# A residual sum made in the PSUM bank by an identity product, and copied into X by ScalarE, in two self-attention passes

## What was changed

TensorE adds a second product to the output product's accumulation: the identity as stationary operand, and `xb` as moving one. The sum then is complete in `y_ps`. ScalarE copies it into X, between its copy of the turned rows and the exponential; VectorE's addition is gone, and its statistics wait for ScalarE's copy. The wait for `xb` moves from VectorE to TensorE.

```diff
@@ TensorE, stage 5
                     pe.wait_ge(s["oT"], t.nth())
                     if at(3).live:
                         pe.wait_ge(s["summed"], at(3).nth())
-                    mm(y_ps, oT[:, t.par, :], wo, start=True, stop=True).then_inc(s["y_ps"], 1)
+                    mm(y_ps, oT[:, t.par, :], wo, start=True, stop=False)
+                    pe.wait_ge(s["xb"], t.nth())
+                    mm(y_ps, ident, xb[:, t.par, :], start=False, stop=True).then_inc(s["y_ps"], 1)
@@ ScalarE
                 routing.act_turned(act, n, at(0))
+                t = at(5)
+                if t.live:
+                    act.wait_ge(s["y_ps"], t.nth())
+                    nc.scalar.activation(m.X[:, t.cols()], y_ps, ACT.Copy).then_inc(tail.x_new, 1)
                 t = at(3)
@@ VectorE
                 t = at(5)
                 if t.live:
-                    dve.wait_ge(s["y_ps"], t.nth())
-                    dve.wait_ge(s["xb"], t.nth())
-                    nc.vector.tensor_tensor(m.X[:, t.cols()], y_ps, xb[:, t.par, :], ALU.add).then_inc(tail.x_new, 1)
                     tail.keep(dve, t)
```

## The program it belongs to

```python
def _L0_attn_ref(x, ...):            # 16 heads of 8, relative positions
    ...
    out = jnp.einsum('bhij,bjhd->bihd', attn, val).reshape(b, s, d)
    out = out @ Wf + bf
    return out

def _L1_attn_ref(x, ...):            # 16 heads, 4 key heads, causal
    ...
    return x + s @ w_o

x = x + _L0_attn_ref(_layernorm(x), ...)
x = x + _L1_attn_ref(_layernorm(x), ...)
```

## Where the time went without the edit

| | |
|---|---|
| median of 3 runs | 1479.85 us (1479.03 to 1492.0) |
| profiled execution, its own time | 1483.54 us |
| span of its records | 1481.7 us |
| mean granted TensorE clock | 0.897 of full |
| TensorE products busy | 1242.6 us (84%) |
| VectorE busy | 1003.2 us (68%) |
| ScalarE busy | 837.2 us (57%) |
| GpSimd busy | 844.6 us (57%) |
| new X in the self attentions (VectorE, L1356) | 64 additions, median 0.274 us, 194.7 to 1262.2 us |
| wait of VectorE for the output product ahead of them | 14.6 us, 17 times |

### Profiler output for the unedited kernel

How to read it: one execution, slowest core, us unless ns; L and a number is a source line. 1 busy time by engine, 2 the same in 40 slices (tenths; PEclk the granted TensorE clock), 3 DMA queues, 4 the chain that set the end, 5 groups by cost and what they waited for, 6 DMA issues and landing times. The chain is left out here.

```text
span 1481.7 us, 49163 instructions
## 1 busy us (share of the span) xinstructions
PE 1242.6 (84%) x15522; PEld 1080.2 (73%) x15523; DVE 1003.2 (68%) x3247; ACT 837.2 (57%) x2658; POOL 844.6 (57%) x1732
## 2 busy tenths in 40 slices
PE   3998688897659994999999999999959888279990
PEld 2777677886659994777777777777748887269990
DVE  5674388787536663788888888888759998423334
ACT  0664376665224441777777777777737676135550
POOL 2674044667736664466666666666534677736660
PEclk9998599787579997999999999999979998579995
DMA  7994651221112222232111111111000000122215
GB/s 234 318 358 150 232 176 51 66 64 46 56 55 67 65 63 73 66 97 65 53 35 53 35 53 35 48 41 37 12 16 3 19 28 29 60 57 70 71 56 177
DMA packets 93091, 121.90 MB, mean 82 GB/s; under 512 B 12401, under 2 KB 66930, under 8 KB 92946
## 3 DMA queue, kind: packets, MB, share of 16 engines
q1 hardware_dynamic: 74258, 82.70, 18.2%
q0 software_dynamic: 13312, 34.69, 6.7%
q10 hardware_dynamic: 5376, 2.63, 0.6%
HBM read 89.48 MB, written 30.49 MB: 81 GB/s over the span
## 5 line engine op out<-in xcount | busy, mean ns | idle before, releaser
L1610 ACT ACTIVATE p_prob<-six,p_nm 128x257 f32<-128x257 f32 x512 | 235.9, 474 | 106.4 <-DVE p_nm L1652 97.3
L1652 DVE TENSOR_REDUCE p_nm<-six 128x2 f32<-128x514 f32 x256 | 165.1, 686 | 43.6 <-PE six L1509 43.3
L1866 PE MATMUL bank<-sb_w,m_experts_aT 128*128 x1152 | 154.9, 278 | 3.0 <-ACT m_experts_aT L1895 2.4
L1845 POOL DMA_INDIRECT expert_outputs<-m_experts_y,m_experts_dest x144 | 142.2, 988 | 26.1 <-POOL m_experts_tiny L1844 15.4
L1882 PE MATMUL six<-m_experts_xT,m_experts_w 128*128 128x128 f32 x1152 | 155.5, 279 | 0.0
L791 POOL DMA_INDIRECT expert_inputs<-p_r_x,p_r_slot x128 | 126.2, 986 | 36.5 <-issue 35.6
L1866 PEld LDWEIGHTS bank<-sb_w,m_experts_aT 128*128 128x128 f32 x1152 | 140.8, 193 | 6.2 <-issue 6.1
L1882 PEld LDWEIGHTS six<-m_experts_xT,m_experts_w 128*128 128x128 f32 x1152 | 142.9, 195 | 0.4
L1390 POOL TENSOR_TENSOR p_score<-p_score,p_mx 128x512 f32<-128x512 f32 x64 | 67.2, 1049 | 128.2 <-DVE p_mx L1335 126.8
L1530 PE MATMUL six<-sb_const,p_prob 128*128 128x128 f32 x1024 | 139.9, 280 | 0.0
L1530 PEld LDWEIGHTS six<-sb_const,p_prob 128*128 128x128 f32 x1024 | 109.6, 141 | 25.5 <-issue 25.2
(11 more groups left out here) (292 smaller groups left out, 3505.0 us busy)
## 6 DMA issues: line engine op xcount, KB each, us to landing
ctxT_ring<-ctxT SPq DMA_DIRECT2D x32, 512.0 KB
ctxN_ring<-ctxN POOLq DMA_DIRECT2D x32, 512.0 KB, 5.7
p_ctxT<-ctxT SPq DMA_DIRECT2D x32, 512.0 KB
m_experts_x<-expert_inputs SPq DMA_DIRECT2D x144, 64.5 KB
bd_scores<-p_rows SPq DMA_DIRECT2D x32, 256.0 KB, 2.8
p_bd<-bd_scores SPq DMA_DIRECT2D x32, 256.0 KB
sb_w<-w SPq DMA_DIRECT2D x32, 256.0 KB, 4.1
p_y<-expert_outputs SPq DMA_DIRECT2D x32, 128.0 KB, 3.4
```

Source lines behind the costliest of these rows:

```text
L1610: last = nc.scalar.activation(prob[:, b, g, :], scores_ps[:, g, 0:CTX], ACT.Exp, bias=nm[:, b % 2, g:g + 1], accum_out=total[:, b % 2, g:g ...
L1652: nc.vector.tensor_reduce(nm[:, b % 2, g:g + 2], scores_ps[:, g:g + 2, 0:CTX], AX.X, ALU.max, negate=True).then_inc(s[most], 1)
L1845: nc.gpsimd.indirect_dma_start(m.ys_dram[:, :], bass.IndirectOffsetOnAxis(ap=dest[:, t.par:t.par + 1], axis=0), y[:, t.par, :], None).then ...
L1866: last = nc.tensor.matmul(ps[6 + t.two][:, 0:D], aT[:, t.two, f * P:(f + 1) * P], m.w2[:, DS(held[p] + f * D, D)], start=(f == 0), stop=(f ...
```

## Expected

VectorE was taken to bound the causal step, with TensorE nearly as busy and less slack in the relative pass. 1479.85 + 5 (causal) + 11 (relative) = 1496 us, range 1473 to 1518.

## On the chip

Change in run time: +1.4%.

The kernel with the change takes 1502.08 us (median of 10 runs, 1499.26 to 1508.18), the kernel before 1480.44 us in the same comparison (10 runs). The ratio is 1.0138, 95% interval 1.0109 to 1.0167: 21.6 us slower by the medians, a small loss clear of the noise. Ratios here are worked out from the single runs, so that they differ a little from the quotient of two medians. The profiled execution took 1500.73 us, its span is 1498.9 us; that of the kernel before has a span of 1481.7 us, so that the profiled pair shows 17.2 us of the loss.

A forecast was written before the change was run, and what follows sets the result against it.

The forecast's parts named there:

- The step on lateness: Self-attention tiles: ScalarE makes X only behind zT, so X comes at 1153.4 to 1153.7 (causal), 0.55 us later (relative).
- The price of the product: Both self-attention passes, TensorE: the added identity product behind the output product takes an estimated 0.2 us more.
- the split of the sum: Predicted loss by self-attention pass: 5 us in the causal pass and 11 us in the relative pass.
- the term of the causal pass: Causal pass, 32 tiles: light tiles gain up to 0.27 us, routing tiles lose up to 0.5; mean +0.15, 5 us in all.
- that of the relative one: Relative pass, 32 tiles: new X 0.55 us later, partly hidden by other waits; +0.35 us a tile, 11 us.
- The other side: Both passes: VectorE the only limit, X mostly ready; 64 tiles return 0.27 us each, 17 us, 1463 us; over 1% faster: 0.13.

## Afterwards

### Why the prediction was right, and where it missed

**The main cause.** The change made the kernel 21.6 us slower (1480.44 to 1502.08 us, ratio 1.0138, 1.0109 to 1.0167) because of where ScalarE's copy stands, behind zT and the turned copy of the routing, so that the new X comes late. (The copy into oT is that of the transposed attention output, zT is the transposed normalised rows of another tile, and the turned copy is that of the rows for the routing, in two tiles of four.) With the same copy moved to stand directly behind the copy into oT, and nothing else altered, the kernel took 1483.41 us, ratio to the kernel before 1.0009 (0.9986 to 1.0032). That is 1.3 of the 1.38%, or 18.7 us by the medians, given back by an order alone.

**The step on lateness held, and was sized too small.** The prediction said that VectorE reaches the addition before ScalarE is through with zT, and that the new X would come 0.2 to 0.5 us later in the causal pass and 0.55 us later in the relative one. In the trace after the change, in a causal step with routing work, the sum was complete at 1202.11 us and ScalarE idle until 1202.47, but the copy began at 1203.32, behind zT and the turned copy, 1.21 us after the sum; VectorE had waited 1.46 us. From the copy into oT to the statistics it was 2.57 us there, and 1.50 us before the change: 1.07 us later, twice the 0.5 us that the forecast had at most for such a tile. The Trainium skill states in "PSUM — Partial Sum Buffer", section "Engine vs sequencer instructions", that the queues of ScalarE, VectorE and GpSimd are strict FIFO. With that the trace agrees: the sum was complete for 0.36 us while ScalarE sat idle ahead of zT, and it took up the copy in the order of its program.

**The price of the product held.** I had put the added product, the identity times `xb` (the old X plus what is added to it), at 0.2 us a tile on TensorE. In the trace TensorE's next product starts 0.22 us behind it in 52 of 64 tiles, and 0.43 us behind it in 10. With the product kept and the sum copied by VectorE, so that ScalarE had nothing to do, the kernel took 1487.03 us, ratio 1.0021 (0.9998 to 1.0044). With the copy on ScalarE and the product, and with it the residual, left out it took 1496.19 us, ratio 1.0082 (1.0056 to 1.0108). The two make 1.03%, the whole change 1.38%, by the medians 7.3 and 16.4 us against 21.6, so that a surplus of the two together is not shown. That the product makes the wait longer is: it stands ahead of the transposition of z, so it puts off zT, and with zT the copy, and VectorE's wait ahead of its statistics is 61.5 us with the product and 51.4 us without.

**What waits.** Two engines wait for the new X. VectorE's waiting ahead of the statistics was 61.5 us where waiting and adding had been 32.1 us before. TensorE's score products had 2.4 us of waits ahead of them before, and 13.1 us plus 8.1 us named for the copy after. They wait because the output product lies in one of the banks that the scores are written to. The Trainium skill states in "PSUM — Partial Sum Buffer", section "PSUM bank collisions raise a hardware error", that one engine's write and another's read of one bank in the same 32 partitions must not meet, even in different columns. No run here shows such a collision. With VectorE's statistics moved behind the choice of experts, its waits fell to 44.1 us and the time to 1495.33 us (ratio 1.0077), so VectorE's wait probably carries part of the loss, though the choice came earlier as well. With the statistics moved further, behind the product into o, the wait ahead of them fell to 3.4 us and nothing was won (1506.69 us, ratio 1.0147): VectorE then waited 53.3 us, where it had been 5.5, for TensorE's product with the values. TensorE's share stays open: with the scores moved behind the query and key products its wait was gone, but VectorE's wait for the scores grew from 7.5 to 26.8 us and the kernel took 1515.41 us.

**The step that failed: the split of the sum.** The prediction gave the relative pass +11 us and the causal one +5, 16 us in all; the medians lie 21.6 us apart. In the profiled pair the passes grew by 6.6 and 10.9 us from first normalisation to last statistics. Of the 10.9 us 3.2 lie ahead of the first statistics of the causal pass, where the granted clock was 0.62 in place of 0.81, and the kernel with the copy moved forward, which has no loss, had them too. From first to last statistics the passes grew by 7.5 and 7.7 us. So the term of the causal pass was too small (+0.15 us a tile forecast, 7.7 / 32 = 0.24 measured) and that of the relative one too large (+0.35 and 7.5 / 32 = 0.23). That their sum came near is in part luck: the two misses had opposite signs. In the causal pass I had averaged a loss of up to 0.5 us and a gain of up to 0.27 us a tile. The loss is not even: in one group of four the distances from statistics to statistics went from 5.75, 5.56, 5.29 and 5.35 us to 7.06, 5.63, 4.85 and 5.03 us, and in the next group one tile lost most again. The tile that is dear by this mark is one where ScalarE has four value copies (1.16 us), two row scalings (1.09 us) and the scaled residual (0.48 us) ahead of the copy into oT. They took as long before the change; what is new stands behind: TensorE waits 0.64 us for oT, the sum is late, and then zT, turned copy and X copy follow one after the other. The single step that I read for the causal pass was a milder one, whose distance went from 5.17 to 5.63 us. In the relative pass the first tile of a group lost too (7.77 to 9.95 us in one group), but its three companions, 7.40, 5.68 and 5.41 us before, took 5.84, 4.81 and 5.31 us, so that this group as a whole was no longer than before (26.3 and 25.9 us); others gave back less. The granted clock there was also higher in the profile of the change than in that of before (0.94 against 0.83 from 250 to 310 us); what that is worth was not told apart, so the relative pass's 7.5 us may be too few.

**The other side.** The rival in which VectorE is the only limit and 17 us come back needed X to be ready when its statistics come up. It was not. Even with the copy moved forward nothing was gained over the kernel before: 1483.41 us. Taking 17.5 us of additions from an engine that is busy 94% of a stretch of the causal pass gave nothing, as the freed time became waiting: 28.1 us in place of 14.6 at this place, and 15.4 in place of 9.4 ahead of the reciprocal, 19.5 us more in all.

### What to carry to other kernels

When work moves to another engine, ask where in that engine's program it will stand, and read the time at which its input is ready against the time at which the engine gets there; the length of the instruction (0.28 us here) matters less than what stands ahead of it (the copy began 1.2 us after its input was complete). Look for the place where that engine is already idle waiting for the same producer: one move of two lines was worth 19 us here. In a pipeline whose steps differ in load, read a whole group of steps, the heaviest among them, and not a single one: the step read for the causal pass understated the loss. And when a wait has been filled, look where it went: 61.5 us of waiting for X became 53.3 us of waiting for another product, with no gain.

### What was not expected of the hardware and the profile

A wait of 61.5 us, the largest that the change made, is put down to "issue" and not to ScalarE's copy, perhaps since a small instruction (a one-column memset) stands between the semaphore wait and the statistics; only the program tells whose it is. The memset's record doesn't help: it starts 0.02 us behind that of the statistics (1203.66 and 1203.64 us), though the program has it ahead of them.

The start of the causal pass, with the same work, took 18.8 us at a granted clock of 0.81 and 22.0 us at 0.62. A difference between two passes of two profiles can hold such a part, and it is seen only when the pass is cut into stretches and the clock of each is read.
